# Bias table over rings 2 and 3, and the last row scatters spread over the outputs, in a fused GNN and mixture-of-experts kernel

## The chip, the cores and the metric

The kernel runs on one core of one Trainium2 chip. The metric is the device time of one execution in microseconds; lower is better. The core's engines are TensorE (PE), VectorE (DVE), ScalarE (ACT), GpSimd (POOL) and SyncE (SP). SyncE only issues DMAs here. GpSimd issues all indirect DMAs, those whose rows are addressed by a column of numbers.

## What is computed

The input `x` has 6250 rows of 256 floats; `dst` holds the target node of each of 100,000 edges. Two stages follow each other:

```python
deg  = count of each node in dst
feats = four centralities of deg (and node_vec), each times a weight row plus a bias row
x    = x + (relu(feats @ W1 + b1) @ W2 + b2)            # GNN stage

xn   = layernorm(x) * gamma + beta                      # with an inner layernorm ahead of it
top_vals, top_idx = top_k(xn @ Wr + br, 2)              # of E = 8 experts
w    = softmax(top_vals)
y    = 0
for e in range(8):
    h   = gelu(xn @ W1[e] + b1[e])                      # 256 -> 512
    y_e = h @ W2[e] + b2[e]                             # 512 -> 256
    y   = y + y_e * w_full[..., e, None]                # zero for all but the two best experts
out  = x + y
```

`b2` of the experts, 8 rows of 256, is the second-layer bias table that the change moves.

## The kernel before

The rows are cut into 49 tiles of 128, and these into 7 groups of 7 (`GROUP = 7`, `GROUPS = 7`). Group g lives in ring g % 5 of one large SBUF tile, `arena`: ring r begins at word `r * RW`, with `RW = 7 * 259 = 1813`. Groups 5 and 6 thus use rings 0 and 1 a second time.

**First stage.** VectorE and TensorE count degrees by one-hot products (L688, L691, L1009). Then, tile by tile, TensorE computes the GNN output, VectorE adds it into the ring (L859), ScalarE normalises, TensorE computes router logits, and VectorE picks the two best experts and works out for each row two places in the DRAM tensor `routed` (`route_places`, L784 to L792, signal `dest_ready`). Each expert has a region of `routed`. GpSimd's `scatter(g, first, end)` (L487) writes each tile of a group to both of its places with two indirect DMAs (L493), which count up `sent[g % 5]`. A group has 14 such scatters, the kernel 98.

**Second stage.** The routed rows are worked off in 56 slots of 256 rows, each of one expert. The first 20 (`EARLY`) hold rows of groups 0 to 3 alone; later ones need all groups. Per slot:

- SyncE loads the slot's rows into one of two buffers `xg` (`load_slot`, L366 to L368), once the buffer is free: `weight_ready` and `xt_ps` of the slot two before;
- TensorE turns it (`turn_x`, L1105), ScalarE applies gamma and beta (`affine`, L590) into `xn`, VectorE splits that into a high and a low part (`split_x`, L908, L910);
- TensorE multiplies by the first weights (L1118 to L1120), ScalarE applies gelu (L609) and converts the first half (L617), VectorE makes the other parts (`split_h`, L919, L921), TensorE multiplies by the second weights (L1134 to L1136);
- VectorE adds the bias out of the table `b2_bc` into the output buffer `ybuf` (`bias_y`, L940), two steps later; ScalarE scales it by the router's weight (L622);
- GpSimd adds the 256 rows into `out` with two indirect DMAs (`send_y`, L506 to L521). A tiny operation on `fence` (L503) stands ahead of them. `send_y` of a slot waits for the slot's output (`y_ready`), for the adds of two slots before, and, where the expert changes, for those of the slot before.

VectorE's `softmax` (L928, L932) of slot s waits for the adds of slot s - 4, and `bias_y` for those of two slots before. So GpSimd can lag behind the others by no more than a few slots.

**The order around the change** is written out by hand. After the first stage the arena's rings come free one by one, and second-stage tiles lie over them: `xn` over the start of ring 2, the bias table from word `3 * RW` (rings 3 and 4), and `ybuf` behind it, in ring 4. SyncE loads slots 0 and 1 when groups 0 to 3 are scattered (L378 to L382), then waits for ring 4, then loads the table (L385), then for each e from 0 to 7 loads slot e + 2 and writes a tile of padding rows (L394). VectorE prepares slots 0 and 1 (weights, leads, softmax, split), waits for the table (`b2_in`, L977), makes counts for the table of late slots (`table_counts`, `table_sums`), does steps 0 and 1, makes the late slots' rows (`table_rows`, L822 to L838), and goes on with step 2, the first that has a bias add. GpSimd scatters groups 0 to 5 as they come, and then sends outputs; behind each of the outputs 0 to 6 it scatters one tile of group 6.

The views of the arena that overlap, before the change (L233 to L238):

```python
at_b2 = 3 * RW
ybuf = view(at_b2 + E * D, 4 * D)...
xn = view(2 * RW, 2 * KD * TILE)...
b2_bc = view(at_b2, E * D)
```

Of the kernel before, what the change touches and what calls it, by code (L numbers as in the profile page):

```python
# [23 lines left out]
GROUP = 7  # L24
RINGS = 5

TILE = 256
# [5 lines left out]

GNN_LOADS = 15

SIGNALS = """
# [17 lines left out]
def gnn_ffn_kernel(nc, x, dst, node_vec, g_wdeg, g_bdeg, g_wbet, g_bbet, g_wclo, g_bclo, g_weig, g_beig,  # L54
                   g_w1, g_b1, g_w2, g_b2, gamma, beta, wr, br, w1, b1, w2, b2, out):
    N, D = x.shape
    E, _, H = w1.shape
    n_edges = dst.shape[0]
    KD, KH = D // P, H // P
# [3 lines left out]
    GROUPS = TILES // GROUP  # L63
# [11 lines left out]
    SLOT_TILES = (2 * N + E * (TILE - 1)) // TILE  # L75
# [6 lines left out]
    with ExitStack() as ctx:  # L82
# [88 lines left out]
        def view(at, words):  # L171
            assert at + words <= ARENA
            return arena[:, at:at + words]

        RW = GROUP * ROW
# [51 lines left out]

        at_b2 = 3 * RW
        at_cmp = at_gt
        assert at_b2 + E * D + 4 * D <= RINGS * RW  # L230
        ybuf = view(at_b2 + E * D, 4 * D).rearrange("p (b h d) -> p b h d", b=2, h=2)
        xn = view(2 * RW, 2 * KD * TILE).rearrange("p (b k n) -> p b k n", b=2, k=KD)
# [9 lines left out]
        S = {}  # L242
# [5 lines left out]
        sent = [sem(f"s_sent{r}") for r in range(RINGS)]  # L248
# [39 lines left out]
        def _(sp):  # L288
# [94 lines left out]

            sp.wait_ge(sent[4], 32 * GROUP)
            sp.dma_start(b2_bc, b2.rearrange("e d -> (e d)").rearrange("(a n) -> a n", a=1).to_broadcast([P, E * D])).then_inc(S["b2_in"], 16)  # L385
            sp.wait_ge(S["fill_ready"], 1)
            for e in range(E):
                s, b = e + 2, e % 2
# [22 lines left out]
        def _(pool):  # L411
# [85 lines left out]
            for g in range(GROUPS - 2):  # L497
                scatter(g)

            def carry_waits(n):  # L500
# [21 lines left out]

            scatter(GROUPS - 2)
            for t in LAST_STORES:
                q, count = store_of(t)
                pool.wait_ge(x1_kept[q], count)
            pool.wait_ge(S["rows_zeroed"], 16)
            for s in range(8):
                send_y(s, s % 4, s + 1, s // 2)
                if s < GROUP:  # L530
                    scatter(GROUPS - 1, s, s + 1)
            with pool.Fori(2, SLOT_TILES // 4 - 1) as i:
                for q in range(4):
                    send_y(4 * i + q, q, 4 * i + q + 1, 2 * i + q // 2)
# [128 lines left out]
        def _(dve):  # L663
# [187 lines left out]
            for slot in range(1, LAST_SLOT + 1):  # L851
                if slot <= TILES:
                    t = slot - 1
                    g, j = divmod(t, GROUP)
# [121 lines left out]
            split_x(1, 1)  # L976
            dve.wait_ge(S["b2_in"], 16)  # L977
            experts = {}
            table_counts(fill, late=True)
            table_sums(late=True)  # L980
            for q in (0, 1):
                expert_step(q, q, 16 * ((q + 1) // 2 + 1), experts, 0)
            table_rows(EARLY, SLOT_TILES)
            for q in (2, 3):
                expert_step(q, q, 16 * ((q + 1) // 2 + 1), experts, 0)
# [199 lines left out]
```

## Time and profile before

| | |
|---|---|
| median of 3 runs | 643.18 us |
| the three runs | 640.02, 643.18, 647.43 us |
| profiled execution | 645.56 us |
| its span, first to last instruction | 643.5 us |
| TensorE busy | 545.2 us (85%) |
| VectorE busy | 492.2 us (76%) |
| GpSimd busy | 374.2 us (58%) |
| ScalarE busy | 358.3 us (56%) |
| mean granted TensorE clock | 0.953 of full speed |

Busy shares are averages over both stages; what a wait costs is read from the rows of its own stretch. In the profile a scatter is a GpSimd row of line L493 and an add of line L519. Their duration is the time GpSimd spends on issuing them; the bytes move afterwards. "DMA" entries in the chain and in the waits are times until a transfer has landed. "issue" is time of an engine in which it waited for nothing that the profile shows. The second stage begins at about 235 us. The slots that the change touches are worked off between 230 and 380 us.

### The profile page before, as it was taken

The numbers are of one execution on the slowest core, as the hardware profiler recorded it, in microseconds if no ns is written. First come the engines' busy times: TensorE is split into PE (matmuls) and PEld (weight loads), VectorE is DVE, ScalarE is ACT, GpSimd is POOL, SyncE is SP. The second block draws the span as 40 slices with busy tenths as digits, with TensorE's granted clock in tenths as the row PEclk, the third lists the DMA queues.
The fourth block names the chain that finished last, engine by engine and source line by source line (L and its number), as shares of the span: only waits on it lengthen the run. The fifth ranks groups of instructions, "written<-read, shape, count | busy, mean of one in ns | idle before, by whom it ended". The sixth has DMA issues, their size and how long they took to land.

```text
span 643.5 us, 15724 instructions
## 1 busy us (share of the span) xinstructions
PE 545.2 (85%) x4415; PEld 513.9 (80%) x4416; DVE 492.2 (76%) x1200; ACT 358.3 (56%) x791; POOL 374.2 (58%) x325
## 2 busy tenths in 40 slices
PE   3995786599999744798989998999999999899970
PEld 3984786377777744798989998999999999899960
DVE  5999998267778672977877988897887887888830
ACT  0212300155566543476767777787878687778730
POOL 2676770002777777668874565665555557565654
PEclk9999999999999757899998999999999999999995
DMA  7732100823577446356654545454546364445442
GB/s 272 161 110 98 33 1 2 246 95 109 174 218 221 159 134 200 117 133 136 141 86 67 94 75 92 66 91 73 92 73 97 66 98 73 84 74 98 67 48 33
DMA packets 58790, 69.26 MB, mean 108 GB/s; under 512 B 13074, under 2 KB 45019, under 8 KB 58636
## 3 DMA queue, kind: packets, MB, share of 16 engines
q0 software_dynamic: 21344, 27.65, 24.5%
q1 hardware_dynamic: 37420, 41.31, 22.7%
q8 instruction: 10, 0.16, 0.1%
q14 instruction: 16, 0.13, 0.1%
HBM read 32.05 MB, written 36.87 MB: 107 GB/s over the span
## 4 chain that ended last, share of the span: by engine, by line
PE 34%; issue 16%; DMA 16%; POOL 16%; DVE 12%; DVEq 2%; ACT 2%; POOLq 1%; ACTq 1%; SPq 0%
DMA out_dram<-arena,y_row 13%; POOL routed L493 12%; PE bank L1009 8%; PE bank L1118 4%; PE bank L1119 4%; PE bank L1120 4%; POOL out_dram L519 3%; DVE arena L691 3%; PE bank L1135 3%; PE bank L1136 2%; PE bank L1134 2%; PE bank L1051 2%; PE bank L1105 2%; DVE arena L688 2%; DVE htl L921 1%
## 5 line engine op out<-in xcount | busy, mean ns | idle before, releaser
L519 POOL DMA_INDIRECT out_dram<-arena,y_row x112 | 193.5, 1727 | 35.6 <-issue 34.9
L493 POOL DMA_INDIRECT routed<-arena,dest x98 | 101.1, 1031 | 88.3 <-DVE dest L792 58.7
L609 ACT ACTIVATE hbuf<-bank,b1cur 128x256 f32<-128x256 f32 x224 | 99.7, 472 | 88.9 <-PE bank L1120 88.9
L1118 PE MATMUL bank<-xth,w1cur 128*128 128x256 f32 x448 | 131.9, 294 | 18.2 <-DVE xtl L910 17.9
L1134 PE MATMUL bank<-w2h,hth 128*128 x448 | 131.0, 292 | 1.5 <-DVE htl L921 1.5
L1119 PE MATMUL bank<-xtl,w1cur 128*128 128x256 f32 x448 | 129.2, 288 | 0.0
L1120 PE MATMUL bank<-xth,w1cur 128*128 128x256 f32 x448 | 129.1, 288 | 0.0
L1135 PE MATMUL bank<-w2l,hth 128*128 x448 | 126.5, 282 | 0.0
L1136 PE MATMUL bank<-w2h,htl 128*128 x448 | 126.4, 282 | 0.0
L1118 PEld LDWEIGHTS bank<-xth,w1cur 128*128 128x128 f32 x448 | 88.0, 196 | 23.3 <-issue 18.7
L1009 PE MATMUL bank<-arena 125*98 125x64 bf16 x800 | 77.7, 280 | 21.7 <-DVE arena L691 21.7
L1009 PEld LDWEIGHTS bank<-arena 125*98 125x98 bf16 x800 | 75.5, 187 | 23.8 <-DVE arena L691 23.3
L1120 PEld LDWEIGHTS bank<-xth,w1cur 128*128 128x128 f32 x448 | 88.4, 197 | 0.0
L1119 PEld LDWEIGHTS bank<-xtl,w1cur 128*128 128x128 f32 x448 | 88.3, 197 | 0.0
L1134 PEld LDWEIGHTS bank<-w2h,hth 128*128 128x128 f32 x448 | 85.3, 190 | 1.9 <-issue 1.9
L1135 PEld LDWEIGHTS bank<-w2l,hth 128*128 128x128 f32 x448 | 85.3, 190 | 0.0
L1136 PEld LDWEIGHTS bank<-w2h,htl 128*128 128x128 f32 x448 | 85.0, 190 | 0.0
L921 DVE TENSOR_TENSOR htl<-hbuf,hth 128x512 fp32r<-128x512 f32 x112 | 77.2, 690 | 3.0 <-ACT hth L617 0.9
L503 POOL TENSOR_TENSOR fence<-fence 128x1 f32<-128x1 f32 x56 | 17.7, 315 | 104.1 <-DMA out_dram<-arena,y_row 64.3
L901 DVE TENSOR_TENSOR w1cur<-w1r,w1cur 128x1024 fp32r<-128x1024 f32 x56 | 68.7, 1226 | 0.0
L590 ACT ACTIVATE arena<-bank,gb 128x256 f32<-128x256 f32 x112 | 57.3, 563 | 9.1 <-PE bank L1105 9.0
L603 ACT CAST w1cur<-w1r 128x1024 fp32r x56 | 58.4, 1044 | 3.5 <-issue 3.5
(178 smaller groups left out, 916.1 us busy)
## 6 DMA issues: line engine op xcount, KB each, us to landing
xg<-routed SPq DMA_DIRECT2D x56, 259.0 KB, 3.0
arena<-in_x_dram SPq DMA_DIRECT2D x6, 896.0 KB, 6.6
w1r<-in_L_ffn_W_dram SPq DMA_DIRECT2D x2, 2048.0 KB, 12.7
hbuf<-in_L_ffn_W_dram SPq DMA_DIRECT2D x8, 512.0 KB, 3.8
out_dram<-arena SPq DMA_DIRECT2D x7, 512.0 KB, 3.6
routed<-pad_rows SPq DMA_DIRECT2D x9, 259.0 KB, 4.1
out_dram<-arena SPq DMA_DIRECT2D x6, 384.0 KB, 2.6
out_dram<-arena,y_row POOLq DMA_INDIRECT x112, 4.3
```

The lines of the kernel that those rows point to most:

```text
L493: pool.indirect_dma_start(out=routed[:, :], out_offset=bass.IndirectOffsetOnAxis(dest[0:rows, g % RINGS, k, j:j + 1], 0), in_=ring[g % RIN ...
L519: pool.indirect_dma_start(out=out[:, :], out_offset=bass.IndirectOffsetOnAxis(y_row[:, q, h:h + 1], 0), in_=ybuf[:, q % 2, h, :], in_offse ...
L609: act.activation(hbuf[:, b, m, :], bank[2 + 2 * b + m // 2][:, (m % 2) * TILE:(m % 2 + 1) * TILE], ACT.Gelu, bias=b1cur[:, b, m:m + 1]).th ...
L901: dve.tensor_tensor(w1cur[:, b, 1, :], w1r[:, bass.ds(e * EW, EW)], w1cur[:, b, 0, :].bitcast(F32), ALU.subtract).then_inc(S["wcur_low"], 1)
L921: dve.tensor_tensor(htl[:, b, m, :], hbuf[:, b, m, :], hth[:, b, m, :].bitcast(F32), ALU.subtract).then_inc(S["htl_ready"], 1)
L1009: mm = pe.matmul(bank[0][0:HI, 0:LO], oh_hi[0:EP, b, t // QUAD, :, t % QUAD], oh_lo[0:EP, b, t // QUAD, :, t % QUAD], start=False, stop=False)
L1118: pe.matmul(o, w1cur[:, b, 0, cols], xth[:, b, k, :], start=(k == 0), stop=False)
L1119: pe.matmul(o, w1cur[:, b, 0, cols], xtl[:, b, k, :], start=False, stop=False)
L1120: mm = pe.matmul(o, w1cur[:, b, 1, cols], xth[:, b, k, :], start=False, stop=(k == KD - 1))
L1134: pe.matmul(o, hth[:, b, k, tok], high, start=(k == 0), stop=False)
L1135: pe.matmul(o, hth[:, b, k, tok], low, start=False, stop=False)
L1136: mm = pe.matmul(o, htl[:, b, k, tok], high, start=False, stop=(k == KH - 1))
```

## The change

The bias table moves to word `2 * RW + 1024`, directly behind `xn`, so that it lies over rings 2 and 3. The output buffers move to the start of ring 4. SyncE loads the table without waiting for ring 4. VectorE waits for the table, and now also for ring 4's scatters, later: behind `table_rows`, ahead of step 2. GpSimd scatters only tiles 0 to 2 of group 5 (`BETWEEN = 3`) ahead of the first output; tiles 3 to 6 of group 5 and all of group 6 go one behind each of the outputs 0 to 10. Twelve outputs instead of eight are written out in line, so the loop starts at 3 instead of 2.

```diff
+BETWEEN = 3
...
-        at_b2 = 3 * RW
+        at_b2 = 2 * RW + 2 * KD * TILE
         at_cmp = at_gt
-        assert at_b2 + E * D + 4 * D <= RINGS * RW
-        ybuf = view(at_b2 + E * D, 4 * D).rearrange("p (b h d) -> p b h d", b=2, h=2)
+        assert at_b2 + E * D <= 4 * RW and RINGS == 5 and 4 * D <= RW
+        ybuf = view(4 * RW, 4 * D).rearrange("p (b h d) -> p b h d", b=2, h=2)
...
             load_slot(0, 0)
             load_slot(1, 1)
 
-            sp.wait_ge(sent[4], 32 * GROUP)
             sp.dma_start(b2_bc, b2.rearrange("e d -> (e d)").rearrange("(a n) -> a n", a=1).to_broadcast([P, E * D])).then_inc(S["b2_in"], 16)
...
             for g in range(GROUPS - 2):
                 scatter(g)
+            scatter(GROUPS - 2, 0, BETWEEN)
...
-            scatter(GROUPS - 2)
             for t in LAST_STORES:
                 q, count = store_of(t)
                 pool.wait_ge(x1_kept[q], count)
             pool.wait_ge(S["rows_zeroed"], 16)
-            for s in range(8):
+            for s in range(12):
                 send_y(s, s % 4, s + 1, s // 2)
-                if s < GROUP:
-                    scatter(GROUPS - 1, s, s + 1)
-            with pool.Fori(2, SLOT_TILES // 4 - 1) as i:
+                g, j = divmod(BETWEEN + s, GROUP)
+                if g < 2:
+                    scatter(GROUPS - 2 + g, j, j + 1)
+            with pool.Fori(3, SLOT_TILES // 4 - 1) as i:
...
             split_x(1, 1)
-            dve.wait_ge(S["b2_in"], 16)
             experts = {}
             table_counts(fill, late=True)
             table_sums(late=True)
             for q in (0, 1):
                 expert_step(q, q, 16 * ((q + 1) // 2 + 1), experts, 0)
             table_rows(EARLY, SLOT_TILES)
+            dve.wait_ge(S["b2_in"], 16)
+            dve.wait_ge(sent[4], 32 * GROUP)
             for q in (2, 3):
                 expert_step(q, q, 16 * ((q + 1) // 2 + 1), experts, 0)
```

GpSimd's queue from the end of the scatters in one piece to the third output, before the change. L503 is the fence of an output, L519 its two adds, L493 the scatters:

```order
L493 DMA routed<-arena,dest 52480x259 x84
L503 TENSOR_TENSOR fence<-fence 128x1
L519 DMA out_dram<-arena,y_row 6506x256 x2
L493 DMA routed<-arena,dest 52480x259 x2
L503 TENSOR_TENSOR fence<-fence 128x1
L519 DMA out_dram<-arena,y_row 6506x256 x2
L493 DMA routed<-arena,dest 52480x259 x2
```

The same place after the change, where these lines are L505, L521 and L494:

```order
L494 DMA routed<-arena,dest 52480x259 x76
L505 TENSOR_TENSOR fence<-fence 128x1
L521 DMA out_dram<-arena,y_row 6506x256 x2
L494 DMA routed<-arena,dest 52480x259 x2
L505 TENSOR_TENSOR fence<-fence 128x1
L521 DMA out_dram<-arena,y_row 6506x256 x2
L494 DMA routed<-arena,dest 52480x259 x2
```

Eight scatters have left the first piece (84 to 76). The alternation of adds and pairs of scatters, which had seven pairs, has eleven.

VectorE's queue around its wait for the table, before the change: the last two rows of slot 1's split, and the first of `table_counts`. `s_b2_in` is the table's signal, `s_dve_step` VectorE's own:

```order
L908 CAST xth<-arena 128x512 [waits s_xn_ready]
L910 TENSOR_TENSOR xtl<-arena,xth 128x512 [waits s_xth_ready]
L798 TENSOR_TENSOR jump<-fill,regions 128x8 [waits s_b2_in]
L799 TENSOR_SCALAR cnt_i<-jump 128x8 [waits s_dve_step]
L800 MEMSET cum 128x24 [waits s_dve_step]
```

After the change `table_counts` waits for nothing, and the last row of `table_rows` is followed by a read of a slot's expert number, which has both waits, and then by the first bias add (L942):

```order
L840 TENSOR_SCALAR slot_row<-arena,start 128x36 [waits s_dve_step]
L952 TENSOR_LOAD slot_ei [waits s_sent4,s_b2_in]
L952 ISA x2
L942 ISA [waits s_weight_ready,s_y_ps]
L942 TENSOR_TENSOR arena<-bank,arena 128x512
```

The wait for the table has moved behind steps 0 and 1 and the late rows, and a wait for ring 4 stands beside it.

## Rows read from the trace of the kernel before

**Rows 1.** The chain that ended last, by line, with shares of the span

```profile
DMA out_dram<-arena,y_row 13%; POOL routed L493 12%; PE bank L1009 8%; PE bank L1118 4%; PE bank L1119 4%; PE bank L1120 4%; POOL out_dram L519 3%; DVE arena L691 3%; PE bank L1135 3%; PE bank L1136 2%; PE bank L1134 2%; PE bank L1051 2%; PE bank L1105 2%; DVE arena L688 2%; DVE htl L921 1%
```

**Rows 2.** The same chain in order of time: start us, us, what

```profile
155.85 1.06 POOL routed L493
...
244.44 0.97 POOL routed L493
245.71 2.46 DMA routed<-arena,dest
248.19 6.37 DMA arena<-in_L_ffn_b_dram
```

**Rows 3.** Waits between 220 and 330 us: us in total, times, longest us

```profile
DVE jump L798 <- DMA arena<-in_L_ffn_b_dram: 11.4, 1, 11.4
...
SPq L385 <- DMA routed<-arena,dest: 16.4, 1, 16.4
```

**Rows 4.** TensorE in order of time: start us, us, what [idle before, releaser]

```profile
256.68 1.12 PE L1105 MATMUL bank<-ident,xg 128*128 128x128 f32 x4 [8.37 <-DMA xg<-routed]
```

**Rows 5.** SyncE's queue in order of time: two slot loads, slot 2's, slot 20's

```profile
230.29 1.52 SPq L368 DMA_DIRECT2D xg<-routed  x2
...
249.36 0.33 SPq L368 DMA_DIRECT2D xg<-routed  x1
...
377.79 0.33 SPq L368 DMA_DIRECT2D xg<-routed  x1
```

**Rows 6.** VectorE in order of time

```profile
237.68 0.21 DVE L932 TENSOR_SCALAR weight<-half_tanh 128x2 f32<-128x2 f32 x1 [0.19 <-ACT half_tanh L598]
...
242.52 0.69 DVE L910 TENSOR_TENSOR xtl<-arena,xth 128x512 fp32r<-128x512 f32 x1
254.59 0.17 DVE L798 TENSOR_TENSOR jump<-fill,regions 128x8 f32<-128x8 f32 x1 [11.37 <-DMA arena<-in_L_ffn_b_dram]
...
259.14 0.22 DVE L890 SCALAR_TENSOR_TENSOR lead<-xg,slot_e 128x2 f32<-128x2 f32 x1
...
260.80 0.68 DVE L921 TENSOR_TENSOR htl<-hbuf,hth 128x512 fp32r<-128x512 f32 x1
...
268.33 0.69 DVE L940 TENSOR_TENSOR arena<-bank,arena 128x512 f32<-128x512 f32 x1 [0.94 <-issue]
```

**Rows 7.** GpSimd in order of time: scatters L493, and fences L503 of single slots

```profile
253.37 0.97 POOL L493 DMA_INDIRECT routed<-arena,dest  x1 [0.30 <-issue]
...
258.46 1.49 POOL L493 DMA_INDIRECT routed<-arena,dest  x1 [0.30 <-issue]
...
270.78 0.68 POOL L503 TENSOR_TENSOR fence<-fence 128x1 f32<-128x1 f32 x1 [4.41 <-ACT arena L622]
...
276.73 0.99 POOL L493 DMA_INDIRECT routed<-arena,dest  x1 [0.30 <-issue]
280.07 0.25 POOL L503 TENSOR_TENSOR fence<-fence 128x1 f32<-128x1 f32 x1 [2.35 <-ACT arena L622]
...
288.14 0.19 POOL L503 TENSOR_TENSOR fence<-fence 128x1 f32<-128x1 f32 x1 [0.68 <-DMA out_dram<-arena,y_row]
...
320.94 1.61 POOL L493 DMA_INDIRECT routed<-arena,dest  x1 [0.30 <-issue]
...
324.46 0.20 POOL L503 TENSOR_TENSOR fence<-fence 128x1 f32<-128x1 f32 x1
...
344.70 0.19 POOL L503 TENSOR_TENSOR fence<-fence 128x1 f32<-128x1 f32 x1 [5.11 <-ACT arena L622]
...
370.26 0.19 POOL L503 TENSOR_TENSOR fence<-fence 128x1 f32<-128x1 f32 x1 [1.51 <-ACT arena L622]
...
633.46 0.19 POOL L503 TENSOR_TENSOR fence<-fence 128x1 f32<-128x1 f32 x1 [2.31 <-DMA out_dram<-arena,y_row]
```

**Rows 8.** ScalarE in order of time: conversion of slot 1's first half

```profile
247.87 0.62 ACT L617 CAST hth<-hbuf 128x512 fp32r<-128x512 f32 x1
```

**Rows 9.** The page's costliest groups: busy, mean ns of one, idle before

```profile
L901 DVE TENSOR_TENSOR w1cur<-w1r,w1cur 128x1024 fp32r<-128x1024 f32 x56 | 68.7, 1226 | 0.0
```

## The prediction

> **What bounds the kernel now.** I read the chain that ended last by line, then the same chain in order of time, then the waits of the stretch that the change touches, and last the rows of each engine there, one by one. By line, the two pieces that lead after "issue" belong to GpSimd's row transfers: the landing of row adds with 13% and the row scatters with 12% [rows 1]. In order of time the scatters lie in one piece: they follow each other without a gap, every 1.28 us, until the 70th, the last of group 4, starts at 245.71 us [rows 2]. The chain then goes through its landing (2.46 us) and through the load of the bias table (6.37 us), and comes out on VectorE at 254.59 us.
>
> The waits say the same from the other side. SyncE's queue held the table's load back for 16.4 us until a scatter had landed, and VectorE stood 11.4 us for the table [rows 3]. TensorE stood 8.37 us for a slot's rows [rows 4]. This is an effect of the first: slot 2's load stands behind the table's on SyncE, is issued at 249.36 us [rows 5], and TensorE has it at 256.68 us, 7.3 us later. The reader should see that nobody uses the table yet. Its first reader, the bias add of slot 0, runs at 268.33 us, and all that VectorE does between 254.59 us and that row needs no bias [rows 6].
>
> From slot 0's output on, the question is whether TensorE or GpSimd sets the pace. A slot's adds begin with a tiny fence row (L503), so the starts of these rows are GpSimd's clock, one per slot [rows 7]. Before slot 0 and before slot 1 it idles (4.41 and 2.35 us, both for ScalarE): there it is not the bound. From slot 2 at 288.14 us to slot 7 at 324.46 us it does two scatters behind every slot's adds and has next to no idle time: five slots in 36.32 us, **7.26 us a slot**. From slot 10 at 344.70 us to slot 14 at 370.26 us, without scatters, a slot takes 25.56/4 = **6.39 us**, and from there to slot 55 at 633.46 us 263.20/41 = 6.42 us. So in slots 2 to 7 GpSimd sets the pace.
>
> **The change part by part.**
>
> *Table over rings 2 and 3.* SyncE no longer waits for ring 4. Rings 2 and 3 were waited for already, ahead of slot 0's load, so the table's load follows the two slot loads, which end at 230.29 + 1.52 = 231.81 us [rows 5]. With the measured 6.37 us it is in at about 238.2 us. VectorE leaves its last row ahead of the stall at 243.21 us [rows 6]. The wait of 11.37 us goes, and what follows moves up by as much if nothing else is late. Next in line is slot 2's load: it goes out once slot 0's weight is there (237.68 us [rows 6]), about 238 us, behind the table. Counting again the 7.3 us that it took behind the table it is in at 245.3 us, and its reader on VectorE, 259.14 us before [rows 6], comes at 247.8 us: 2.5 us to spare. ScalarE had converted the first half of slot 1 by 248.49 us [rows 8]; its reader, 260.80 us before [rows 6], comes at 249.4 us. So the full **-11.4 us** is taken; its other end is zero, if one of these is late by as much.
>
> *The new waits on VectorE,* for the table and for ring 4, stand ahead of step 2, behind the late table rows. Behind them are queued the bias adds and with them the whole stream. VectorE is through with those rows at 268.33 - 0.94 = 267.4 us [rows 6], so it gets there at about 256 us; ring 4's last scatter has landed at 248.2 us, the table at 238.2 us. Cost zero, with 7.8 us of cover; without cover it would cost what the scatters are late.
>
> *The output buffers* stay in ring 4, the normalised tiles in ring 2: a few words of address, no instruction. Zero.
>
> *Only three tiles of group 5 ahead of the adds.* Six scatters instead of fourteen follow the 70th. The sixth starts at 253.37 us and ends at 254.34 us [rows 7]. The first add comes at 270.78 - 11.37 = 259.4 us, so GpSimd has 5.1 us of idle time ahead of it. Had all fourteen stayed there (they ended 4.41 us ahead of the first add's fence row, at 266.4 us), the adds could not start before that; this part of the change is what lets the adds follow VectorE's gain.
>
> What the six cost when VectorE works beside them: with VectorE idle one takes 0.97 us, the one at 258.46 us, when it is back at work, 1.49 us [rows 7]. Six times 0.52 is 3.1 us, inside the 5.1 us: zero in the sum, which stays at -7.9 us. The Trainium skill, page "SBUF — State Buffer", section "Who interferes with whom", speaks against this part: VectorE and GpSimd share a port pair, whoever has it keeps it for its whole instruction, and the other blocks fully. By that rule in its hardest form the sum would be -5.6 us; what it would do here is a rival below, worked out from rows.
>
> *Eight scatters moved behind.* They are in no way saved: slots 0 to 3 now carry the rest of group 5, and group 6 moves from slots 0 to 6 to slots 4 to 10. Eleven slots carry a pair instead of seven, so four more slots, 7 to 10, run at the pace of slots 2 to 7. Bounds for one such slot: below, nothing, since GpSimd waits for landings in slots without a pair anyway; above, a whole pair, 2 x 1.28 = 2.55 us, or 3.52 us by the dearest one (320.94 to 324.46 us [rows 7]). I take the measured difference, 7.26 - 6.39 = 0.87 us, since these rows already contain waits, stretching and pairs together. Four times 0.87 is **+3.5 us**.
>
> *SyncE and the late slots.* Slot 20 is the first to need groups 5 and 6. Its load goes out at 377.79 us [rows 5]; the last pair of scatters begins at 320.94 us. It moves by four slots, 29 us, less 11.4 us, to 338.6 us; with its own 3.5 us and a landing like the 2.46 us of [rows 2] it is in by 345 us, against 369.9 us for the load. Zero, with 25 us to spare.
>
> **Sum:** -11.4 + 3.5 = -7.9 us. The profiled execution took 645.56 us (span 643.5 us and 2.1 us around it), so its like would take 637.7 us. It stands 2.4 us above the median of the three runs, 643.18 us; from the median I get **635.3 us**.
>
> **The rivals.**
>
> *The extra scatters are free (18%).* For it: between the second add of a slot and its landing GpSimd idles anyway in slots without scatters, and the landings of [rows 1] are the chain's largest line. Against: slots 2 to 7 did run slower than 10 to 14. It gives 643.2 - 11.4 = 631.8 us.
>
> *The extra scatters cost their full time (12%).* GpSimd would be the bound in slots 7 to 10 with nothing hidden: 4 x 2.55 = 10.2 us, gain 1.2 us, 642.0 us. Against it stands the measured 0.87 us.
>
> *Slower, by the same queue (7%).* If each moved pair behaves like the dearest, 3.52 us, since adds and scatters now lie together for eleven slots, it is 14.1 - 11.4 = +2.7 us: 645.9 us. The place is GpSimd's queue in slots 7 to 10; it decides from 11.37/4 = 2.84 us a pair on. For it: the pairs got dearer towards slot 6. Against it: two scatters like the one at 276.73 us (0.99 us, and 0.30 us between them) make 2.6 us.
>
> *GpSimd is late for the first add (6%).* If each of the six scatters waits out one whole weight subtraction of VectorE, 1.23 us [rows 9], they end at 254.3 + 7.4 = 261.7 us, 2.3 us after the first add could start: gain 5.6 us, 637.6 us. This is the hardest form of the rule of the page "SBUF — State Buffer" of the Trainium skill; the row of 1.49 us agrees that VectorE's work stretches a scatter, but by 0.52 us and not by a whole instruction.
>
> *The change does not do what it says (5%):* the stall moves to slot 2's load. The table's load now runs beside scatters and slot 1's load; if it took twice its 6.37 us it would land at 244.5 us and slot 2 at up to 251.8 us, 4.0 us too late. Gain 3.9 us, 639.3 us.
>
> **How the numbers follow.** My case has 52%; by the run-to-run spread it holds some 633 to 638 us. The range reaches down to the free scatters less 1.3 us for spread, 630.5 us, and up past their full price, 642.5 us; the slower rival and the tails are left out, some 15%. One per cent, 6.4 us, is about what a measurement of this kernel can tell from no change. Below 636.8 us lie four fifths of my case, all of the free scatters and some of the small rivals: 0.62. Above 649.6 us lies only the slower case with more spread: 0.04. The rest, 0.34, is within 1%.
>
> **What would show it.** VectorE's wait for the table is gone and no wait of over 3 us stands between 240 and 260 us; slot 2's load goes out about 238 us; the first fence row starts near 259.4 us with idle time ahead of it, and the waits ahead of step 2 are short. The fence rows of slots 2 to 11 lie about 7.3 us apart and slot 14's near 362.4 us. Slot 20's load does not wait for a scatter. I am wrong in the first term if SyncE or VectorE waits elsewhere before 260 us, and in the second if slots 7 to 10 take clearly under 6.6 us or over 8 us each.

## The result: 1.4% faster, near the forecast

The changed kernel takes 634.95 us (median of 4 runs, 632.87 to 636.62), the kernel before 643.63 us (4 runs, 640.02 to 647.43). The ratio is 0.9856, with a 95% interval of 0.9823 to 0.9888: 9.3 us less, between 7.2 and 11.4 us. Two more occasions gave 0.9869 (0.9835 to 0.9903) and 0.9864 (0.9835 to 0.9892). The forecast was 635.3 us and 7.9 us less. Some executions of several of these kernels, the one before among them, showed a granted clock of 0.87 to 0.88 instead of 0.95 to 0.96 and took 658 to 670 us; all ratios are of the others alone.

The two profiled executions differ by more, 645.56 against 632.87 us. The one of before lies 2 us above the median of its runs, the one of after is the fastest of its own. So the difference of the two traces, 12.7 us, is not the gain; stretches inside them are compared below, and the size of an effect is taken from the repeated runs.

The waits between 240 and 260 us, where VectorE's wait for the table stood ([rows 3]), are now these (engine, line, waited for: us in total, times, longest):

```profile
POOL fence L505 <- ACT arena L624: 5.3, 1, 5.3
ACT hbuf L611 <- PE bank L1123: 3.2, 3, 1.9
...
ACT half_tanh L600 <- DVE lead L895: 1.7, 1, 1.7
```

GpSimd waits 5.3 us for the first output, which is the idle time that the forecast had ahead of the first fence; nobody else waits for as much as 2 us at a time. SyncE's queue shows why (start, us; the order is that of [rows 5]):

```profile
229.55 1.52 SPq L370 DMA_DIRECT2D xg<-routed  x2
231.11 0.66 SPq L386 DMA_DIRECT2D arena<-in_L_ffn_b_dram  x1
237.92 0.33 SPq L370 DMA_DIRECT2D xg<-routed  x1
...
366.83 0.33 SPq L370 DMA_DIRECT2D xg<-routed  x1
```

The table's load (L386) goes out at 231.11 us, directly behind the two slot loads, and not at 248.19 us as in [rows 2]. Slot 2's follows at 237.92 us instead of 249.36 us. The last row is slot 20's load. The list of SyncE's waits between 300 and 400 us has only the two signals that free its buffer, no scatter:

```profile
SPq L369 <- DVE weight L934: 71.9, 15, 6.2
SPq L376 <- PE bank L1108: 8.6, 10, 1.5
```

VectorE in order of time, the places of [rows 6]: the end of slot 1's split, the first count, the reads of slot 2's lead, and the first bias add:

```profile
241.98 0.69 DVE L912 TENSOR_TENSOR xtl<-arena,xth 128x512 fp32r<-128x512 f32 x1
242.59 0.16 DVE L800 TENSOR_TENSOR jump<-fill,regions 128x8 f32<-128x8 f32 x1
...
246.81 0.24 DVE L892 SCALAR_TENSOR_TENSOR lead<-xg,slot_e 128x2 f32<-128x2 f32 x1
...
255.11 0.24 DVE L840 TENSOR_SCALAR slot_row<-arena,start 128x36 int32<-128x36 f32 x1
256.05 0.69 DVE L942 TENSOR_TENSOR arena<-bank,arena 128x512 f32<-128x512 f32 x1 [0.69 <-PE bank L1139]
```

The count follows the split without a gap. Both waits moved ahead of the bias add are over when VectorE gets there: the only thing the add waits for is TensorE, 0.69 us. From the split to the add it was 25.8 us (242.52 to 268.33 us) and is 14.1 us (241.98 to 256.05 us).

GpSimd, the places of [rows 7]: the last scatters in one piece, the fences (L505) of slots 0 to 2, 7, 10, 11, 14 and 55, and the pair behind output 10:

```profile
245.24 1.31 POOL L494 DMA_INDIRECT routed<-arena,dest  x1 [0.30 <-issue]
246.86 0.97 POOL L494 DMA_INDIRECT routed<-arena,dest  x1 [0.30 <-issue]
248.13 1.28 POOL L494 DMA_INDIRECT routed<-arena,dest  x1 [0.30 <-issue]
249.71 0.97 POOL L494 DMA_INDIRECT routed<-arena,dest  x1 [0.30 <-issue]
250.99 0.97 POOL L494 DMA_INDIRECT routed<-arena,dest  x1 [0.30 <-issue]
252.26 0.97 POOL L494 DMA_INDIRECT routed<-arena,dest  x1 [0.30 <-issue]
258.50 0.68 POOL L505 TENSOR_TENSOR fence<-fence 128x1 f32<-128x1 f32 x1 [5.27 <-ACT arena L624]
...
267.80 0.24 POOL L505 TENSOR_TENSOR fence<-fence 128x1 f32<-128x1 f32 x1 [2.35 <-ACT arena L624]
...
275.41 0.19 POOL L505 TENSOR_TENSOR fence<-fence 128x1 f32<-128x1 f32 x1 [0.23 <-DMA out_dram<-arena,y_row]
...
311.41 0.20 POOL L505 TENSOR_TENSOR fence<-fence 128x1 f32<-128x1 f32 x1
...
331.59 0.24 POOL L505 TENSOR_TENSOR fence<-fence 128x1 f32<-128x1 f32 x1
...
336.21 1.78 POOL L494 DMA_INDIRECT routed<-arena,dest  x1 [0.30 <-issue]
338.30 1.57 POOL L494 DMA_INDIRECT routed<-arena,dest  x1 [0.30 <-issue]
339.90 0.20 POOL L505 TENSOR_TENSOR fence<-fence 128x1 f32<-128x1 f32 x1
...
359.28 0.58 POOL L505 TENSOR_TENSOR fence<-fence 128x1 f32<-128x1 f32 x1 [3.27 <-DMA out_dram<-arena,y_row]
...
621.05 0.19 POOL L505 TENSOR_TENSOR fence<-fence 128x1 f32<-128x1 f32 x1 [2.27 <-DMA out_dram<-arena,y_row]
```

The first fence starts 12.3 us earlier than the 270.78 us of [rows 7]. Of that, 0.74 us came from ahead of the change (slot 0's load is at 229.55 instead of 230.29 us); 11.5 us are the change. Slots 2 to 11 take (339.90 - 275.41)/9 = 7.17 us each. At slot 14 the lead is 370.26 - 359.28 = 11.0 us, less the 0.74 us 10.2 us. In two more traces of the changed kernel it is 8.6 and 10.5 us there.

TensorE's granted clock is a rival that the prediction did not name. While VectorE stood for the table and TensorE for slot 2's rows, it fell to 0.54 between 252 and 256 us and 0.50 between 256 and 260 us, its lower level; after the change it is 1.00 in both stretches. At the first fence this left no mark of its own: the fence moved by 11.5 us, and the lifted wait was 11.37 us.

### The profile page after: what moved, and what is told of

It reads as the page before. It is cut to its first block, busy times and chain, and to the rows that moved or that the text cites. A ratio compares the mean times of both kernels' runs of the same rounds, so it can differ in the third digit from the quotient of the medians.

```text
span 630.8 us, 15715 instructions
## 1 busy us (share of the span) xinstructions
PE 541.7 (86%) x4415; PEld 510.5 (81%) x4416; DVE 494.0 (78%) x1200; ACT 357.9 (57%) x791; POOL 371.6 (59%) x325
## 4 chain that ended last, share of the span: by engine, by line
PE 38%; DVE 18%; issue 14%; DMA 12%; POOL 10%; DVEq 2%; ACT 2%; POOLq 1%; ACTq 1%; SPq 0%
DMA out_dram<-arena,y_row 11%; PE bank L1012 8%; POOL out_dram L521 7%; PE bank L1054 4%; PE bank L1121 4%; PE bank L1122 4%; PE bank L1123 4%; DVE arena L693 3%; PE bank L1138 2%; PE bank L1139 2%; PE bank L1137 2%; POOL routed L494 2%; PE bank L1072 2%; PE bank L1108 2%; DVE arena L690 2%
## 5 line engine op out<-in xcount | busy, mean ns | idle before, releaser
L521 POOL DMA_INDIRECT out_dram<-arena,y_row x112 | 194.2, 1734 | 34.9 <-issue 33.7
L494 POOL DMA_INDIRECT routed<-arena,dest x98 | 99.1, 1012 | 87.9 <-DVE dest L794 58.4
L1121 PE MATMUL bank<-xth,w1cur 128*128 128x256 f32 x448 | 131.4, 293 | 19.6 <-DVE xtl L912 19.5
L505 POOL TENSOR_TENSOR fence<-fence 128x1 f32<-128x1 f32 x56 | 17.3, 309 | 95.2 <-DMA out_dram<-arena,y_row 73.3
L690 DVE TENSOR_TENSOR arena<-arena 125x1568 bf16<-125x1568 bf16 x50 | 58.3, 1165 | 0.2 <-PE bank L1012 0.2
```

What stands on the lines that cost most here:

```text
L494: pool.indirect_dma_start(out=routed[:, :], out_offset=bass.IndirectOffsetOnAxis(dest[0:rows, g % RINGS, k, j:j + 1], 0), in_=ring[g % RIN ...
L521: pool.indirect_dma_start(out=out[:, :], out_offset=bass.IndirectOffsetOnAxis(y_row[:, q, h:h + 1], 0), in_=ybuf[:, q % 2, h, :], in_offse ...
L690: dve.tensor_tensor(oh_hi[0:EP, b, :, :, :], dst_hi[0:EP, cols].rearrange("p (q t) -> p q t", t=QUAD).unsqueeze(2).to_broadcast([EP, quads ...
L1121: pe.matmul(o, w1cur[:, b, 0, cols], xth[:, b, k, :], start=(k == 0), stop=False)
```

## The experiments

Each kernel is the changed one with one edit, unless it says otherwise. Ratios are to the kernel before, with 95% intervals. The first four shared one set of 17 runs of the kernel before (median 642.01 us), the next four another of 21 (644.46 us), the last three in the table a third of 11 (643.69 us). The kernel with the short tile first ran once. The fences are those of each run's own profile; their traces start up to 2.6 us apart (slot 0's load at 229.1 to 231.7 us), which is subtracted where a difference is worked out.

| run | ratio | interval | first fence, us | slot 0's load, us |
|---|---|---|---|---|
| the change again | 0.9869 | 0.9835 to 0.9903 | 258.51 | 229.62 |
| table only | 0.9878 | 0.9848 to 0.9908 | 265.97 | 229.90 |
| scatters only | 1.0045 | 1.0028 to 1.0063 | 269.47 | 229.08 |
| five tiles ahead | 0.9852 | 0.9826 to 0.9879 | 258.95 | 229.16 |
| waits early | 0.9942 | 0.9917 to 0.9968 | 265.51 | 231.66 |
| every second slot | 0.9844 | 0.9808 to 0.9880 | 260.02 | 230.74 |
| eight more pairs | 0.9948 | 0.9921 to 0.9975 | 258.97 | 230.00 |
| table only, spread | 0.9861 | 0.9825 to 0.9898 | 267.34 | 229.89 |
| the change, beside the next two | 0.9864 | 0.9835 to 0.9892 | 259.02 | 230.09 |
| every second slot, again | 0.9844 | 0.9815 to 0.9873 | 258.88 | 229.09 |
| five tiles ahead, again | 0.9848 | 0.9819 to 0.9876 | 259.57 | 229.41 |

**The change again.** No edit.

> The changed kernel as it is, in more rounds, as the base of the others. Theory A (as forecast: the lifted wait gives 11.4 us, the four extra slots with a pair take back 0.87 us each): 7.9 us faster. Theory B (the pair is mostly hidden, about 0.3 us each, as the fences of slot 14 in the two traces suggest, 1.3 us lost instead of 3.5): about 10 us faster. Theory C (the extra pairs are free): 11.4 us.

0.9869 is 8.4 us less (6.2 to 10.6 us). That lies at A's 7.9 us; B's 10 us is inside the interval, C's 11.4 us is not.

**The table alone.** All scatters stay where they were before the change.

```diff
-            scatter(GROUPS - 2, 0, BETWEEN)
+            scatter(GROUPS - 2)
...
-                g, j = divmod(BETWEEN + s, GROUP)
-                if g < 2:
-                    scatter(GROUPS - 2 + g, j, j + 1)
+                if s < GROUP:
+                    scatter(GROUPS - 1, s, s + 1)
```

> The new places of table and output buffers and the moved waits, but the scatters as before: all of group 5 ahead of the first output, group 6 behind outputs 0 to 6. Theory A and B alike: GpSimd ends its 84th scatter near 266 us, so the first fence comes near 266.5 us instead of 270.8, and GpSimd has no idle time until slot 7; the gain is the idle time of before, 4.4 + 2.35 + 0.7 = about 7 us, and the moved scatters add only what the change has above that (A: 0.7 us, B: 3 us). Rival D (the lifted wait alone is the change, scatters do not matter): 10 us or more, as e0. Rival E (GpSimd's late start is fully passed on and the pace of slots 2 to 7 gets worse by adds piling up): under 5 us.

0.9878, 7.8 us less (5.9 to 9.8 us): the 7 us that A and B had. The whole change is 0.6 us faster, uncertain by 2.9 us, and so not to be told from it. Its GpSimd rows are the fences of slots 0, 1, 7 and 14:

```profile
265.97 0.20 POOL L505 TENSOR_TENSOR fence<-fence 128x1 f32<-128x1 f32 x1
...
272.46 0.20 POOL L505 TENSOR_TENSOR fence<-fence 128x1 f32<-128x1 f32 x1
...
315.69 0.20 POOL L505 TENSOR_TENSOR fence<-fence 128x1 f32<-128x1 f32 x1
...
359.74 0.51 POOL L505 TENSOR_TENSOR fence<-fence 128x1 f32<-128x1 f32 x1 [1.07 <-DMA out_dram<-arena,y_row]
```

Counted from slot 0's load, the first fence comes 7.2 us later than with the whole change, without idle time ahead of it (no bracket), but slot 14's comes after 129.8 us, where three traces of the whole change have 129.5 to 131.4 us. What the whole change gains at slot 0 it gives back by slot 14, and eleven slots and not seven carry a pair there. The rearranged scatters are worth nothing that these runs can tell. Rivals D (10 us or more) and E (under 5 us) fall.

**The scatters alone.** The kernel before with the scatters of the change.

```diff
+BETWEEN = 3
...
+            scatter(GROUPS - 2, 0, BETWEEN)
...
-            scatter(GROUPS - 2)
...
-            for s in range(8):
+            for s in range(12):
                 send_y(s, s % 4, s + 1, s // 2)
-                if s < GROUP:
-                    scatter(GROUPS - 1, s, s + 1)
-            with pool.Fori(2, SLOT_TILES // 4 - 1) as i:
+                g, j = divmod(BETWEEN + s, GROUP)
+                if g < 2:
+                    scatter(GROUPS - 2 + g, j, j + 1)
+            with pool.Fori(3, SLOT_TILES // 4 - 1) as i:
```

> The table and its waits as before the change, the scatters as after it: three tiles of group 5 ahead of the outputs, eleven slots with a pair. The first output comes at the old time, so only the price of four more slots with a pair is left. Theory A: 3.5 us slower than before. Theory B: about 1.3 us slower. Theory C: no difference.

1.0045 is 2.9 us slower than before (1.8 to 4.0 us). For four more slots with a pair that is 0.72 us each (0.45 to 1.0), if the eight scatters taken out from ahead of the outputs save nothing. A's 3.5 us is inside, B's 1.3 us and C's nothing are not. GpSimd idles 16.4 us ahead of the first fence in this run, and the fence comes 40.4 us after slot 0's load as before (40.5 us):

```profile
269.47 0.35 POOL L506 TENSOR_TENSOR fence<-fence 128x1 f32<-128x1 f32 x1 [16.38 <-ACT arena L625]
```

Slot 2's fence, though, comes after 55.8 us and not 57.9 us. Two traces of the kernel with five tiles ahead, below, differ by 1.8 us at that fence as well, so this may be chance; if it is not, a pair costs up to 1.2 us.

**Five tiles ahead of the first output.**

```diff
-BETWEEN = 3
+BETWEEN = 5
```

> The change with five instead of three tiles of group 5 ahead of the first output. Four more scatters, 5.1 us, go into GpSimd's idle time of 5.27 us ahead of the first fence; nine slots carry a pair instead of eleven. Theory A: 1.7 us faster than the change, if the first fence is not late. Theory B: 0.6 us faster. Theory C: the same. If the four scatters are stretched by VectorE's work by over 0.2 us in all, the first fence is late by that much, which takes from each.

0.9852 against 0.9869 is 1.1 us faster than the change, the way and about the size that A said, but the intervals overlap nearly whole. The idle time ahead of the first fence is used up to 0.88 us:

```profile
258.95 0.68 POOL L505 TENSOR_TENSOR fence<-fence 128x1 f32<-128x1 f32 x1 [0.88 <-ACT arena L624]
```

Counted from slot 0's load this fence is 0.9 us later than with the change (29.8 against 28.9 us), though GpSimd is not late: the output itself is. In the second trace of this kernel, from the three runs beside each other below, GpSimd is late as well: the fence is 1.2 us later than in the change beside it and has no idle time ahead of it. The ten scatters after the 70th took 2.0 us more than ten times 0.97 us.

```profile
257.95 1.60 POOL L494 DMA_INDIRECT routed<-arena,dest  x1 [0.30 <-issue]
259.57 0.24 POOL L505 TENSOR_TENSOR fence<-fence 128x1 f32<-128x1 f32 x1
```

So five tiles are all that the idle time holds, and the later fence takes part of A's 1.7 us back: 1.1 us was measured here and 1.0 us in the second set.

**VectorE's waits where the old one stood.**

```diff
             split_x(1, 1)
+            dve.wait_ge(S["b2_in"], 16)
+            dve.wait_ge(sent[4], 32 * GROUP)
             experts = {}
...
             table_rows(EARLY, SLOT_TILES)
-            dve.wait_ge(S["b2_in"], 16)
-            dve.wait_ge(sent[4], 32 * GROUP)
```

> The change, but with VectorE's two waits where the one for the table stood before, ahead of the counts for the late slots. VectorE comes there at 242.6 us and ring 4 lands near 247.5 us. Theory A (what VectorE loses is passed on in full): 5 us slower than the change, the first fence near 263.5 us instead of 258.5. Rival F (GpSimd, which in the run with the table alone started 7.5 us later and ended as early, is the real bound of slots 0 to 13, so that a later first output costs little): under 1.5 us slower than the change, since GpSimd only idles longer ahead of the first fence while its own work from there on is the same; this needs slots 0 to 13 to catch up.

0.9942 against 0.9869 is 4.7 us slower than the change, uncertain by 2.8 us; against 0.9856, its lowest ratio, 5.5 us. VectorE's row shows the wait, now for ring 4's scatter:

```profile
249.45 0.17 DVE L800 TENSOR_TENSOR jump<-fill,regions 128x8 f32<-128x8 f32 x1 [4.62 <-DMA routed<-arena,dest]
```

The first fence is 5.0 us later than with the change (265.51 - 231.66 against 258.51 - 229.62), and the time follows. So VectorE's path to the first outputs is what counts, and rival F (under 1.5 us) falls. With the table loaded early but the waits in the old place more than half of the gain is gone. The wait that costs this is ring 4's alone: in this run the table was loaded from 233.22 us on and took 7.8 us, so it was in at 241.0 us, and VectorE came to the waits at 244.8 us. The table's own wait could have stayed where it was.

**Pairs in every second slot.** Five tiles ahead, and the nine pairs at chosen outputs.

```diff
-BETWEEN = 3
+BETWEEN = 5
+BEHIND = (0, 1, 2, 3, 5, 7, 9, 11, 13)
...
-                g, j = divmod(BETWEEN + s, GROUP)
-                if g < 2:
-                    scatter(GROUPS - 2 + g, j, j + 1)
+                if s in BEHIND:
+                    g, j = divmod(BETWEEN + BEHIND.index(s), GROUP)
+                    scatter(GROUPS - 2 + g, j, j + 1)
```

> The change with five tiles of group 5 ahead of the first output and the nine pairs behind outputs 0, 1, 2, 3, 5, 7, 9, 11 and 13, so that from slot 3 on only every second slot carries one. Theory A (each pair costs its slot 0.8 us, wherever it is): as with five tiles ahead and nine slots in a row, 2 us faster than the change. Theory G (a pair costs because GpSimd has no slack left in slots that follow each other, 7.1 us of work against a pace of 6.3 us; with a slot of some 5 us of work in between the pair is hidden): 4 to 6 us faster than the change, slots 3 to 13 at a mean of 6.4 us.

0.9844 against 0.9869 is 1.6 us faster than the change, but they did not run together, and either interval reaches 2 us to each side. The trace spoke for G at first. These are the fences of slots 9 to 12:

```profile
324.12 0.26 POOL L506 TENSOR_TENSOR fence<-fence 128x1 f32<-128x1 f32 x1 [1.50 <-ACT arena L625]
...
331.58 0.25 POOL L506 TENSOR_TENSOR fence<-fence 128x1 f32<-128x1 f32 x1
...
338.02 0.68 POOL L506 TENSOR_TENSOR fence<-fence 128x1 f32<-128x1 f32 x1 [2.12 <-DMA out_dram<-arena,y_row]
...
345.02 0.20 POOL L506 TENSOR_TENSOR fence<-fence 128x1 f32<-128x1 f32 x1
```

Slots 9 and 11 carry a pair and take 7.5 and 7.0 us, slot 10 has none and takes 6.4 us. From slot 3 to slot 13 a slot takes 6.49 us, in the change 6.87 us. So three kernels were run once more beside each other.

> The change once more, on the same chip and beside the two below, since its ratio (0.9869) and that of every second slot (0.9844) were taken on different chips and their intervals overlap. It gives the base: about 0.987.

> Five tiles ahead and every second slot, again, beside the change. Theory A (a pair costs its slot about 0.7 us wherever it is): 1.4 to 2 us faster than the change beside it. Theory G (pairs in every second slot are hidden): 4 to 6 us faster. The profile of the first run spoke for G in slots 3 to 13 (6.5 us a slot), its rounds rather for A.

> Five tiles ahead and nine pairs in a row, again, beside the two. Theory A: as fast as every second slot, 1.4 to 2 us faster than the change. Theory G: 3 to 4 us slower than every second slot.

0.9864, 0.9844 and 0.9848: every second slot is 1.3 us faster than the change and 0.3 us faster than the same nine pairs in a row. In their traces the last fence, counted from slot 0's load, comes 390.4 us after it with every second slot, 392.1 us with nine in a row and 392.2 us in the change. That is A's size and not the 4 to 6 us of G, though single traces of one kernel differ by as much: in three of the change the last fence comes after 391.5 to 394.9 us. The mean of slots 3 to 13 flattered it, since its last pair, the dear one below, comes only behind output 13. At slot 15's fence, when all have sent their pairs, it leads the change by 2.3 us (133.6 against 135.9 us from slot 0's load). Whether every second slot is worth 0.3 or 1.7 us over nine in a row, these runs do not tell.

**Eight more pairs.** Behind outputs 11 to 18 a pair writes rows of group 6 into a second tensor.

```diff
-            for s in range(12):
+            for s in range(20):
...
+                elif s <= 18:
+                    for k in range(2):
+                        pool.indirect_dma_start(
+                            out=spare_rows[:, :],
+                            out_offset=bass.IndirectOffsetOnAxis(dest[0:P, 1, k, s % 4:s % 4 + 1], 0),
+                            in_=ring[1][0:P, s % 4, :], in_offset=None).then_inc(extra_sent, 16)
```

> The change and a pair of scatters more behind each of the outputs 11 to 18, eight pairs, that write rows of group 6 into a second tensor which nobody reads. Theory A: 8 x 0.87 = 7.0 us slower than the change. Theory B: 8 x 0.3 = 2.6 us. Theory of the full price: 8 x 2.55 = 20 us. The last pair ends before slot 19's adds, and nothing else waits for these scatters.

0.9948 against 0.9869 is 5.1 us slower than the change, 0.64 us a pair (0.74 us against its ratio of 0.9856). With both intervals the difference is uncertain by some 2.8 us, 0.3 to 1.0 us a pair: A's 0.87 us and B's 0.3 us both touch it. The full price, 20 us, falls by far.

**The table alone, with the pairs spread.** All of group 5 ahead, group 6 behind outputs 1, 3, 5, 7, 9, 11 and 13.

```diff
-BETWEEN = 3
+BETWEEN = 7
+BEHIND = (1, 3, 5, 7, 9, 11, 13)
```

The loop over the outputs is that of every second slot.

> The new places and waits, all of group 5 ahead of the first output as in the run with the table alone, and the seven pairs of group 6 behind outputs 1, 3, 5, 7, 9, 11 and 13 instead of 0 to 6. Theory G: GpSimd starts 7.5 us late at slot 0 but catches up in the slots without a pair, so it ends as early as the version with every second slot or up to 1.5 us earlier, since it has two pairs fewer: 5 to 7 us faster than the change. Theory A: the same number of pairs as in the run with the table alone and so the same time, 0 to 1 us faster than the change.

0.9861, beside 0.9878 for the table alone and 0.9869 for the change: 1.1 and 0.5 us, which these intervals do not tell from nothing. The 5 to 7 us of G are not there.

**The short tile first.** Group 6's tiles in reverse order.

```diff
+                    j = GROUP - 1 - j if g else j
                     scatter(GROUPS - 2 + g, j, j + 1)
```

> The change with the tiles of group 6 scattered in the reverse order: its last tile, of 106 rows, behind output 4, its first behind output 10. Theory T (the dear pair at the end, 1.6 and 1.6 us instead of 1.0 and 1.0, belongs to the tile of 106 rows): the dear pair stands behind output 4, and the one behind output 10 takes 1.0 and 1.0 us. Rival Q (the queue gets dearer the longer adds and scatters alternate): the dear pair stays behind output 10. The time as a whole stays that of the change within what one look can tell.

One run: 635.52 us beside 643.97 us for the kernel before. The pair behind output 4, which is now the tile of 106 rows, and the one behind output 10:

```profile
293.62 1.89 POOL L494 DMA_INDIRECT routed<-arena,dest  x1 [0.31 <-issue]
295.81 1.57 POOL L494 DMA_INDIRECT routed<-arena,dest  x1 [0.30 <-issue]
...
336.99 0.99 POOL L494 DMA_INDIRECT routed<-arena,dest  x1 [0.30 <-issue]
338.29 1.11 POOL L494 DMA_INDIRECT routed<-arena,dest  x1 [0.30 <-issue]
```

The dear pair went with the tile. In the trace of after it stands behind output 10 (1.78 and 1.57 us), in that of before behind output 6. Rival Q falls.

## Why the prediction was right, point by point

*What bounds the kernel.* That VectorE's wait stood on the path and that nobody needed the table yet is shown by the lifted wait and by the run with the waits back in their old place: 5.0 us at the first fence gave 4.7 us in the whole.

*The first term, -11.4 us.* The wait of 11.37 us vanished whole; the first fence moved by 11.5 us. Its numbers for what is next in line held: the table's load at 231.1 us, slot 2's at 237.9 us, its reader not waiting, the first fence at 258.5 us for 259.4 us. One number under it was wrong. The table's load was taken with its old 6.37 us and took 9.1 us, from its issue to its landing, beside the scatters and slot 1's load. It was thus in at about 240.2 us, still 15 us ahead of VectorE. The rival in which the stall moves to slot 2's load had seen that danger, with twice the time as its price; slot 2's lead was read at 246.81 us without a wait.

*The new waits cost nothing,* as forecast: neither shows in the trace.

*The six scatters beside VectorE's work.* The allowance of 6 x 0.52 = 3.1 us was too large. It took one row of 1.49 us for all, though VectorE was back at work from 254.59 us on and the three scatters from 254.64 us to 257.19 us took 0.97 us each. The six took 6.47 us in all, 0.65 us over six times 0.97 us; in four more traces with the same six it was 0.65 to 1.5 us over. In this trace 5.27 us of idle time was left where 5.1 us had been forecast without any stretching, so the zero in the sum held.

The rival in which each of the six waits out a whole weight subtraction did not come about, and the rows say why. These are VectorE's subtraction and its split beside the scatters at 246.86, 248.13 and 249.71 us above, and a scatter with its subtraction from the run with five tiles ahead:

```profile
247.34 1.23 DVE L903 TENSOR_TENSOR w1cur<-w1r,w1cur 128x1024 fp32r<-128x1024 f32 x1
...
249.67 0.77 DVE L912 TENSOR_TENSOR xtl<-arena,xth 128x512 fp32r<-128x512 f32 x1
```

```profile
247.54 1.23 DVE L903 TENSOR_TENSOR w1cur<-w1r,w1cur 128x1024 fp32r<-128x1024 f32 x1
```

```profile
247.62 1.99 POOL L494 DMA_INDIRECT routed<-arena,dest  x1 [0.30 <-issue]
```

The scatter of 246.86 us began ahead of the subtraction and took 0.97 us. The one of 248.13 us began with 0.44 us of it left and took 0.31 us longer; the one of 247.62 us had 1.15 us left and took 1.02 us longer. In the 14 traces, between 150 and 355 us, 258 scatters start beside such an operation alone (the two-input operations on `w1cur`, `xtl` and `htl`, and the casts of the split): 235 take what was left of it less 0.13 us longer, to within 0.05 us (over 0.97 us, or over 1.57 us for the 106-row tile, of which more below). In the other 23 the operation had begun at most 0.05 us earlier; there the scatter keeps its 0.97 us and the operation is the one that takes longer, 0.77 instead of 0.69 us, as in the row of 249.67 us. Beside a `tensor_reduce` (252.26 us above, with 0.44 us left) and beside the additions of the first stage, which take one input from TensorE's banks, a scatter keeps its 0.97 us; only the first scatter of each trace there takes 1.06 or 1.07 us. So a scatter pays the rest of one operation, at most 1.03 us here, and the subtraction comes once a slot: six in a row cannot meet it.

The Trainium skill's page "SBUF — State Buffer", section "Who interferes with whom", states that whoever issues first has the shared port pair for its whole instruction while the other is blocked. Where VectorE is first the rows agree, to the 0.13 us; where the scatter is first, VectorE's operation loses 0.08 us and not a whole scatter. It fits that a scatter needs the port only for a moment, some 0.13 us after its start, but that was not tried. The prediction left out the condition: the Trainium skill's page states the block for VectorE's two-port modes, has a `tensor_tensor` with two inputs from SBUF contend only with what GpSimd reads, and tells of a probe in which a `tensor_tensor` did not stall a DMA. Here one did, by 1.02 us, and the measurement decides.

*The second term, +3.5 us.* Right in kind, somewhat too large. The run with the scatters alone has +2.9 us (1.8 to 4.0 us), the run with eight more pairs 0.64 us a pair for 0.87 us, and the 11.5 us at the first fence less the 8.4 to 9.3 us of the whole leave 2.2 to 3.1 us. Slots 2 to 11 took 7.17 us each, for 7.26 us forecast. Slot 14's fence was forecast for 362.4 us, 132.1 us after slot 0's load; in three traces it came after 129.5 to 131.4 us. The rows of before show what was mis-sized. This is slot 6's fence, which [rows 7] leave out:

```profile
316.47 0.21 POOL L503 TENSOR_TENSOR fence<-fence 128x1 f32<-128x1 f32 x1
```

Slot 6, with the dear pair, took 324.46 - 316.47 = 7.99 us and slots 2 to 5 (316.47 - 288.14)/4 = 7.08 us each. The forecast counted a fifth of the dear pair into each of four further slots, but there is only one dear pair, which moves. Without it the term is 4 x (7.08 - 6.39) = 2.8 us. Which slots without a pair are taken matters as well: 7 to 9 took 6.75 us each, and the mean from slot 7 to slot 14 is 6.54 us, with which the term would be 4 x (7.08 - 6.54) = 2.2 us. After the change slots 7 to 9 take 6.73 us each with their pairs, and slot 10, with the dear one, 8.31 us.

*What the change does not owe to its second half.* The prediction said that taking eight scatters from ahead of the first add lets the adds follow VectorE's gain. At the first fence this is so, by 7.2 us. For the whole it does not show: with the table alone the kernel was as fast within what the runs can tell. The prediction's own rows would have told it: with all fourteen scatters ahead, the adds start at 266.4 us, 4.4 us earlier than before, and the idle time ahead of slots 1 and 2 (2.35 and 0.68 us in [rows 7]) goes too, 7.4 us in all, beside 7.9 us for the whole change. That sum was left out, and the share of the two halves was thereby told wrongly, though their total was near.

*The slower rival* rested on pairs that get dearer towards slot 6. There is one dear pair, that of the 106-row tile, and it was dear in each place that it had in these runs.

## What to carry to other kernels

Ask of each wait for a table who reads the table first. When the buffer it lies over is what makes it late, lay it over one that comes free earlier, and put each remaining wait directly ahead of its reader. Here that mattered for ring 4's wait, with about 5 of the 8 to 9 us. The late wait without the early load was not tried; an estimate from [rows 4], [rows 5] and [rows 6] gives it 2.5 us, since slot 2's rows, queued behind the table, were there only at 256.7 us and their reader was due at 247.8 us.

Work that is moved out of an idle stretch of a queue into a stretch where that queue sets the pace is not free. Take its price from the pace of slots with and without it, and leave out the slots that are dear for a reason of their own (0.72 us by measurement, 0.87 us by the rows with the dear slot, 0.69 us without it, neither nothing nor the 2.6 us of its duration). Where one half of a change enables the other, work out the sum with each half alone; it costs two subtractions and tells whether the second is worth its code.

## What the runs showed of the hardware

A scatter of 106 rows keeps GpSimd longer than one of 128: 1.57 us against 0.97 us where VectorE does not stretch it, in all 14 traces and wherever it stood among the outputs. With the stretch the first of the two takes up to 2.0 us. The rows are of the same width, and both are issued in the same way; what in the row count does it was not tried.

A scatter that starts while VectorE works on one of the operations named above is held up by what is left of it, less 0.13 us (1.02 us longer with 1.15 us left), and one that starts first is not. So what counts is what VectorE is doing at the moment of the start, not how busy it is. All scatters here are of one kind, so what in a scatter meets VectorE was not tried.

The 1 MB load of the bias table took 6.4 us in the two traces in which it ran late and 7.5 to 9.5 us in the twelve in which it went out directly behind two slot loads. Its place in the arena had changed too; which of the two did it was not tried.

A pair takes 2.6 us to issue and cost the kernel 0.6 to 0.9 us by the middle values of each way it was measured, with intervals from 0.3 to 1.0 us. It fits that GpSimd idles 1.4 to 5.1 us ahead of the fence in most slots without a pair, for a landing or for ScalarE ([rows 7] and the rows of every second slot); that this idle time is what hides the rest was not tried by itself.
